# Order phase of a graph network kernel: ranks summed into their table by an unrolled VectorE program, 16-bit ramp, timetable of 36 slots

**Trace summary.** The page is one execution under the profiler, slowest core; times in us unless marked ns, Lnnn a source line. Parts: engine busy times, 40 slices in busy tenths (PEclk is TensorE's granted clock), DMA queues, the critical chain, the costliest instruction groups (busy, mean ns, idle before and its releaser), DMA issues. The chain is left out here.

```text
span 4679.1 us, 74940 instructions
## 1 busy us (share of the span) xinstructions
PE 3451.4 (74%) x14875; PEld 2154.3 (46%) x14875; DVE 3026.8 (65%) x13808; ACT 2178.3 (47%) x6059; POOL 2747.0 (59%) x2728
## 2 busy tenths in 40 slices
PE   4887999999999767657564023598999997367752
PEld 2443666666666455546453022344555554333332
DVE  4886888888888578544465752136777776166741
ACT  2555999999999522324233761222333332212210
POOL 2003888888888467244250524656777776777766
PEclk9998999999999756668697565558999998555555
DMA  1000111111111256578796665322323332433332
GB/s 24 0 0 22 45 48 46 46 43 48 46 46 46 37 132 151 143 133 148 164 191 178 136 161 139 91 78 61 70 69 71 67 71 69 119 88 94 93 104 75
DMA packets 575794, 396.84 MB, mean 85 GB/s; under 512 B 137628, under 2 KB 526655, under 8 KB 575622
## 3 DMA queue, kind: packets, MB, share of 16 engines
q1 hardware_dynamic: 461878, 271.93, 20.7%
q0 software_dynamic: 60944, 97.02, 13.1%
q10 hardware_dynamic: 52800, 26.22, 1.9%
HBM read 237.48 MB, written 159.56 MB: 85 GB/s over the span
## 5 line engine op out<-in xcount | busy, mean ns | idle before, releaser
L1495 POOL TENSOR_TENSOR dense_rstd<-dense_mv,power 125x4 f32<-125x4 f32 x400 | 420.6, 1053 | 471.3 <-DVE dense_mv L1491 468.7
L1517 ACT ACTIVATE dense_h<-dense_x,dense_shift,dense_rstd 125x128 f32<-125x128 f32 x1600 | 657.9, 489 | 49.4 <-DVE dense_shift L1504 49.4
L619 POOL DMA_INDIRECT layer_near<-into,rec_by_dst x200 | 202.8, 1014 | 339.0 <-POOLq L62 222.3
L1485 DVE BATCH_NORM_STATS2 dense_stats<-dense_x 125x6 f32<-125x128 f32 x1600 | 348.8, 280 | 13.4 <-DMA dense_x<-x 2.7
L619 POOL DMA_INDIRECT dense_near<-starts,entry x200 | 227.6, 1138 | 47.6 <-issue 44.2
L619 POOL DMA_INDIRECT enter_x<-x,rec_by_dst x200 | 199.9, 999 | 86.8 <-issue 57.3
L390 PE MATMUL dense_bank<-ident,dense_h 125*128 125x125 f32 x1600 | 229.1, 275 | 26.5 <-ACT dense_h L1517 25.0
L619 POOL DMA_INDIRECT filter_near<-from,rec_by_dst x200 | 206.3, 1032 | 64.0 <-issue 60.7
L1495 POOL TENSOR_TENSOR gru_rstd<-gru_mv,power 128x2 f32<-128x2 f32 x200 | 162.5, 813 | 135.2 <-DVE gru_mv L1491 135.2
L619 POOL DMA_INDIRECT gru_out<-from,rec_by_dst x200 | 199.4, 997 | 60.9 <-issue 60.9
L390 PEld LDWEIGHTS dense_bank<-ident,dense_h 125*128 125x128 f32 x1600 | 188.4, 143 | 86.5 <-issue 50.3
(11 more groups left out here) (380 smaller groups left out, 10705.9 us busy)
## 6 DMA issues: line engine op xcount, KB each, us to landing
dense_x<-x SPq DMA_DIRECT2D x100, 224.0 KB
out<-dense_y SPq DMA_DIRECT2D x100, 224.0 KB
sum_msg<-message SPq DMA_DIRECT2D x75, 256.0 KB
into<-sum_sums ACTq DMA_DIRECT2D x75, 256.0 KB, 2.9
kept<-enter_x SPq DMA_DIRECT2D x100, 128.0 KB
layer_near<-into SPq DMA_DIRECT2D x200, 64.0 KB
message<-layer_message SPq DMA_DIRECT2D x200, 64.0 KB, 4.8
layer_x<-kept SPq DMA_DIRECT2D x100, 128.0 KB
```

The lines of the kernel that those rows point to most:

```text
L619: return pool.indirect_dma_start(out=out, out_offset=None, in_=table, in_offset=bass.IndirectOffsetOnAxis(ap=index, axis=0), bounds_check= ...
L1485: last = v.bn_stats(self.stats[l][:, i, 0:6], src[:, i, :])
L1495: return pool.tensor_tensor(self.rstd[l][:, :], self.mv[l][:, :, 1], c.power[0:self.p, 0:self.u], ALU.pow)
L1517: last = self.nc.scalar.activation(out[l][:, i, :], src[:, i, :], ACT.Relu, bias=self.shift[l][:, i:i + 1], scale=self.rstd[l][:, i:i + 1])
```

**Old kernel.**

| what | value |
|---|---|
| median of 3 runs | 4675.18 us (lowest 4672.23) |
| the profiled execution | 4681.21 us, span 4679.1 us |
| PE busy in the span | 3451.4 us (74%) |
| DVE busy | 3026.8 us (65%) |
| ACT busy | 2178.3 us (47%) |
| POOL busy | 2747.0 us (59%) |
| mean granted TensorE clock | 0.789 of full |

**Reference program.**

```python
x   = jax.random.normal(..., (50000, 128), jnp.float32)
src = jax.random.randint(..., (12500,), 0, 50000, jnp.int32)
dst = jax.random.randint(..., (12500,), 0, 50000, jnp.int32)
edge_index = jnp.stack([src, dst])
h = jnp.maximum(_layernorm(x, axis=-1), 0.0)
x = x + _L0_gnn_ref(h, edge_index, L0_gnn_W_l, L0_gnn_b_l, L0_gnn_W_r)
...
# in the layers
agg = jax.ops.segment_sum(msg, dst, num_segments=N_NODES)
```

**Modification.**

`found`, a tile of one column, goes: `tensor_tensor_reduce` now puts its sum into the rank's column of the `rank` table, and the copy and its semaphore step "kept" go. The one-hot of a lane now also waits for the lane's last sum. The ramp is made as U16 and not as F32. VectorE's program of the phase is written out for all rounds in place of a loop; TensorE and ScalarE keep their loops. The list of nine stages becomes a timetable of 36 slots, in which the stages stand at unequal distances and lanes are 9 slots apart.

```diff
-    DV = ["lo", "hi", "before", "rank", "kept"]
+    DV = ["lo", "hi", "before", "rank"]
...
-    STAGES = ["one-hot", "turn", "turned", "same", "before", "snapshot", "add", "look", "keep"]
+    STAGES = timetable(36, {"one-hot": 3, "turn": 5, "turned": 6, "same": 12, "snapshot": 14, "before": 20, "add": 21, "look": 26, "keep": 33})
...
-        ramp = w.one("ramp", [P, NHI])
+        ramp = w.one("ramp", [P, NHI], U16)
...
-        found = w.sb("found", [P, 1])
...
                     if again(j):
                         dve.wait_ge(pe_done[l], count(PE, j - 1, "rank"))
+                        dve.wait_ge(dve_done[l], count(DV, j - 1, "rank"))
...
                     if again(j):
-                        dve.wait_ge(dve_done[l], count(DV, j - 1, "kept"))
+                        dve.wait_ge(dve_done[l], count(DV, j - 1, "rank"))
                     nc.vector.tensor_tensor_reduce(product[l][:, :], work[l][:, 0:NHI], onhi[l][:, :], 1.0, 0.0,
-                                                   ALU.mult, ALU.add, found[l][:, :]).then_inc(dve_done[l], 1)
-                    dve.wait_ge(dve_done[l], count(DV, j, "rank"))
-                    nc.vector.tensor_copy(column(rank[:, k], t), found[l][:, :]).then_inc(dve_done[l], 1)
-
-                rounds(dve, STAGES, {"one-hot": onehot, "before": before, "keep": keep}, n_rounds, FEW)
+                                                   ALU.mult, ALU.add, rank[:, k, t:t + 1]).then_inc(dve_done[l], 1)
+
+                rounds(dve, STAGES, {"one-hot": onehot, "before": before, "keep": keep}, n_rounds, FEW, unrolled=True)
```

**Outcome.** The edit saved 1.6% of the run time.

The kernel takes 4597.29 us (median of 4 runs, 4594.24 to 4597.54). The kernel before took 4674.32 us beside it (median of 4). One of these four runs took 8797.91 us; the ratio is taken from the fast runs alone, and leaves it out. The ratio to the kernel before is 0.9835, with a 95% interval of 0.9816 to 0.9854: 77 us less, by the interval 68 to 86 us. The prediction was 4615 us, 60 us less; the time lies in its range of 4588 to 4650, and the direction is the forecast one, but the gain was put too low.

A forecast was written before the change was run, and what follows sets the result against it. VectorE was taken to pace the order phase at 1.59 us a tile, with TensorE next; a likeliest pace of 1.29 us saves 0.30 us on 200 tiles, 60 us, giving 4615 us, between 4588 and 4650.

The forecast's parts named there:

- VectorE sets the pace, and savings in the phase reach the end one for one: Order phase: VectorE limits each 1.59 us tile; barriers before and after mean nothing overlaps, so savings shorten the kernel equally.
- Writing the program out saves the loop's turn, 0.05 us a tile: VectorE, order phase: the written-out program takes away the loop's turn, 3.1 us of issue per 100 us, about 0.05 us a tile.
- Removing the copy saves 0.24 us a tile: VectorE, order phase: of 0.35 us from accumulator read to next multiply, the read needs about 0.1, so 0.24 us go.
- The 16-bit ramp saves between nothing and 0.13 us, taken as 0.07 us: VectorE's two comparisons: twice the rate over 519 elements would save 0.13 us a tile, no gain nothing; half was taken.
- VectorE alone would need 1.23 us: Order phase: VectorE's own time per tile after the savings from copy, loop turn and ramp, 1.23 us.
- TensorE comes next, and sets about 1.29 us: Order phase: TensorE's own period about 1.25 us, with a loop turn to add; likeliest pace 1.29 us a tile.
- The timetable can take TensorE's wait away: TensorE, order phase: even slots can remove the short one-hot wait within 1.37 us between looks, giving about 1.25 us.
- The other side, a VectorE program fetched too slowly: Order phase: slow fetching of VectorE's written-out program makes a tile take 1.75 us, 32 us more in all, 4707 us.

**Why the direction was right and the size too small.**

The main cause of the 77 us is the order phase, which shrank from 328.6 to 252.7 us because VectorE, the engine that set its pace, lost about a third of the time that it needs per tile (1.60 us before, about 1.07 us after). The phase stopped shrinking where TensorE became the limit, at 1.21 us a tile.

| edit | phase, us | against |
|---|---|---|
| kernel before | 328.6 | |
| timetable alone | 328.8 | +0.2 on before |
| 16-bit ramp alone | 309.3 | -19.3 on before |
| VectorE's program written out, alone | 295.5 | -33.1 on before |
| all four parts | 252.7 | -75.9 on before |
| all but the sum into the table | 261.8 | +9.1 on all four |
| all but the timetable | 261.8 | +9.0 on all four |
| all but the 16-bit ramp | 253.5 | +0.8 on all four |

Point by point, with distances of starts in 200 to 300 us of each run:

- **VectorE sets the pace, and savings in the phase reach the end one for one.** Right. The timetable alone, which touches only the order of the slots, moved nothing (ratio 0.9999), while two edits of VectorE's work alone took 33.1 and 19.3 us off the phase. The kernel's 77 us are the phase's 75.9 us within the interval. One run is an exception: with the copy put back the kernel as a whole grew by more than the 9.1 us of its phase, for the dense phase behind took 8 us longer, at a clock of 0.98 in several stretches, and why is open.
- **Writing the program out saves the loop's turn, 0.05 us a tile.** This term was mis-sized most. Alone it took 33.1 us off the phase, 0.17 us a tile. Two things went from VectorE's time. The turn of the loop made one multiply-to-comparison distance in four 0.49 us where the others were 0.20 or 0.21 us, which is 0.07 us a tile; the prediction took only the idle time in front of the one-hot, 3.1 us in 100. And the distance from the accumulator read to the next multiply, with wait and copy in it, fell from 0.32 us in the mean to 0.19 us. Of these 0.20 us together, 0.03 were lost again as the product waited for TensorE once in four tiles. The 0.13 us at the copy had been counted, but as the price of the copy.
- **Removing the copy saves 0.24 us a tile.** Mis-sized the other way. The 0.35 us from read to multiply on which it rested was the longest of four lanes (0.35, 0.35, 0.29 and 0.27 us). With the program written out, read, wait and copy took 0.19 us of VectorE's time, and putting them back cost 9.1 us, 0.045 us a tile, as TensorE was the limit by then. The step that left 0.1 us for the accumulator read also failed: after the change the read and the next multiply start together.
- **The 16-bit ramp saves between nothing and 0.13 us, taken as 0.07 us.** Half the cost of 519 elements at 0.53 ns is 0.14 us, which is what the upper bound should have been. The comparisons went from 419 to 319 ns and from 279 to 246 ns, so the cost per further element went from (419 - 279) / 263 = 0.53 ns to (319 - 246) / 263 = 0.28 ns. Where VectorE waited for nothing, the distance from the first comparison to the product went from 0.53 to 0.39 us: the whole 0.14 us, so taking half was wrong for VectorE's own need. What the phase gained by it was less: 0.10 us a tile with the ramp alone, next to nothing in the full change. The Trainium skill, page "VectorE: DVE Perf Modes", section "The perf-mode tier table", has `tensor_scalar` at twice the base rate for fp32 and at four times for bf16 data in SBUF; here the ramp was uint16 and the result bf16. By that rule the cost per element halves, and the trace agrees, with 0.53 and 0.28 ns.
- **VectorE alone would need 1.23 us.** It came to about 1.07 us: the 1.26 us a tile with the copy put back, where VectorE waited for nothing, less its 0.19 us.
- **TensorE comes next, and sets about 1.29 us.** The mechanism was right, the number too high: this is the step that put the total 17 us off. It rested on 1.37 us between two looks, read in a kernel in which TensorE waited for a one-hot in every tile, on a guess of 1.25 us without that wait, and on a loop turn added to it. Without the wait the distance is 1.16 us, and the row of before held it: the matmul that turns the one-hot started 0.28 us after the matmul ahead of it there, and 0.05 us after it now. The turn of TensorE's loop shows in none of the distances after. With one wait for ScalarE in four tiles the mean is 1.21 us. (1.29 - 1.205) x 200 is 17 us, the gap between 60 and 77 us.
- **The timetable can take TensorE's wait away.** Right only in part. The wait for one-hots went because VectorE became faster: with the old list in the full kernel it is 3.8 us in 100, where it was 25.1 before. The timetable is worth 9.0 us there: it takes away the rest of this wait (0.2 us are left), and without it TensorE issued the look late once in four tiles, and VectorE's product waited 6.5 us in 100 for it, where it waits 4.1 us with it.
- **The other side, a VectorE program fetched too slowly.** It did not come: idle time for issue before the one-hot fell from 3.1 to 0.3 us in 100 us.

The parts do not add up, and the table shows why. The ramp is worth 19.3 us where VectorE is late in every tile, and 0.8 us where VectorE at 1.21 us and TensorE at the same are level.

Three things remain open. In the loop the copy writes to a register's address and its wait is for a register's value, and no run changed one of the two alone. One trace points at the wait: the product writes to a fixed address in the loop too, and with the 16-bit ramp alone, where it seemed to wait for TensorE, it started about 0.50 us after TensorE's matmul began, against 0.36 or 0.37 us in the written-out program. The second is TensorE's wait for ScalarE once in four tiles, which no run took away. In that tile TensorE's order has the matmul that waits in front of the histogram's add, and in the other three behind it. The third is the one-hot's new wait for the lane's last sum, which no run took out; the one-hot starts 0.20 or 0.21 us after the multiply with it, as before without it. A rank summed straight into the table from within a loop was not tried.

**To carry to other kernels.**

Before sizing the removal of one small instruction in a loop, look at the gap around it, in every lane: here two fifths of it (0.32 us, 0.19 us with the copy left in) went when the program was written out. That edit alone took 33.1 us; removing the copy took a further 9.1 us at the end, where TensorE was the limit. For the limit that comes next, take the engine's start distances and take its waits out of them, as its shortest distance in a kernel where it waits is still too long: of the 1.37 us, 0.23 were waiting, and 1.16 us came. When two engines are nearly level, undo each part of a change as well as doing it alone; the two answers bound its worth.

**What the runs showed of the hardware.**

- VectorE in a loop had 0.22 us in the mean from the accumulator read to a one-element copy to a register's address (0.20 to 0.25); with VectorE's program written out, and with it fixed addresses and values, it was 0.12 us with the same wait.
- The turn of VectorE's loop made the distance from a multiply to the next comparison 0.49 us in place of 0.20 us, once a round of four tiles.
- When nothing waited for the accumulator read, the next operation started together with it, 0.49 us after the product, in all 82 tiles of the stretch.
- Halving the comparisons' cost per element also let the product behind them start earlier: 0.23 us after the large comparison with the 16-bit ramp (the changed kernel with the copy put back), where it was 0.33 us with the F32 ramp (the kernel before).
